# Nine expert weight blocks cast to bfloat16 in memory before they are loaded, and the core tiles spread anew

## The diff under test

Nine blocks, the w2 blocks of groups 11 to 19, are copied by DMA from their float32 place in memory to a new bfloat16 tensor in memory. These copies go into the same queue of GpSimd: four blocks behind the first two Wo blocks, two behind the third, three behind the fourth. In the ring these blocks are then loaded from the new tensor, without conversion and with 4 KB in a row per partition, behind a wait for all the casts. The table CORE is written anew: groups 7 to 10 hold 6 core tiles where they held 2, groups 11 to 18 hold 16 where they held 20. The semaphore of the casts is the one that the overflow path used for its zeroing.

```diff
-CORE = {3: (0, 1), 4: (1, 2), 5: (1, 2), 6: (1, 2), 7: (0, 1), 8: (0, 1),
-        11: (0, 1), 12: (0, 1), 13: (1, 2), 14: (1, 2), 15: (1, 2),
-        16: (1, 2), 17: (1, 2), 18: (1, 2)}
+CORE = {3: (0, 1), 4: (1, 2), 5: (1, 2), 6: (1, 2), 7: (0, 2), 8: (0, 2),
+        9: (0, 1), 10: (0, 1), 11: (1, 1), 12: (1, 1), 13: (1, 1), 14: (1, 1),
+        15: (1, 1), 16: (1, 1), 17: (1, 1), 18: (1, 1)}
+CAST = [EX0 + 2 * g + 1 for g in range(11, 20)]
+CAST_PARTS = [CAST[0:4], CAST[4:6], CAST[6:9]]
...
+    wb = nc.dram_tensor("wb", [len(CAST), 2, 128, 4096], BF16, kind="Internal")
...
+    def wbq(blk, q):
+        return wb.ap()[CAST.index(blk), q // 2, :,
+                       (q % 2) * 2048:(q % 2) * 2048 + 2048]
...
-    f_zero = sem("o_zeroed")
+    f_zero, n_cast = s_cast, 16 * 4 * len(CAST)
...
+        def cast(blocks):
+            for blk in blocks:
+                for q in range(4):
+                    e.dma_start(two(wbq(blk, q)), wsrc(blk, q)).then_inc(s_cast, 16)
...
         block("E", WO[1], WO0 + 1)
+        cast(CAST_PARTS[0])
         e.wait_ge(s_q, 20)
         block("S", WO[2], WO0 + 2)
+        cast(CAST_PARTS[1])
         e.wait_ge(s_hn, 16)
         e.wait_ge(s_kv, 16)
         block("B0", WO[3], WO0 + 3)
+        cast(CAST_PARTS[2])
         e.wait_ge(s_w, 16)
         block("C0", DN[0], DN0)
...
                 w, ld = HALF[what]
+                if what[0] in CAST:
+                    e.wait_ge(s_cast, n_cast)
                 for q in range(2):
-                    e.dma_start(two(w[:, q * 2048:(q + 1) * 2048]),
-                                wsrc(what[0], 2 * what[1] + q)).then_inc(ld[q][0], 16)
+                    if what[0] in CAST:
+                        src, dst = wbq(what[0], 2 * what[1] + q), w
+                        e.dma_start(dst[:, q * 2048:(q + 1) * 2048],
+                                    src).then_inc(ld[q][0], 16)
+                    else:
+                        e.dma_start(two(w[:, q * 2048:(q + 1) * 2048]),
+                                    wsrc(what[0], 2 * what[1] + q)
+                                    ).then_inc(ld[q][0], 16)
```

More of the change, by code:

```diff
@@ L392, in build_nc @@
     s_scat = sem("scattered")
+    s_cast = sem("cast")
     s_lx = [sem(f"rows_in{i}") for i in range(4)]
@@ L1721, in gpsimd @@
         with e.If(reg > 0):
-            n = 0
+            n = n_cast
             for r0 in range(MAIN, ROWS, 128):
```

## What the kernel has to compute

```python
q, k, v = x @ Wq.T + bq, x @ Wk.T + bk, x @ Wv.T + bv
sq, sk = elu(q) + 1, elu(k) + 1
kv = einsum('bhsd,bhse->bhde', sk, v)
attn = einsum('bhsd,bhde->bhse', sq, kv) / (norm + 1e-6)
x = layernorm(x + attn @ Wo.T)

h = x @ down_w + down_b
topv, topi = top_k(softmax(x @ router_w + router_b - cost), 2)
gate = softmax(topv)
# per token, its two experts, gated
y  = sum_k gate[k] * (gelu(gelu(h) @ w1[topi[k]] + b1) @ w2[topi[k]] + b2)
y += 0.1 * (gelu(gelu(h) @ shared_w1 + b) @ shared_w2 + b)
out = layernorm(x + y @ up_w + up_b + gelu(x) @ core_w + core_b)
```

## Where the time went without the edit

| what | before |
|---|---|
| median of three runs | 1205.29 us (1202.38 to 1205.41) |
| the profiled execution's own time | 1199.97 us |
| its span (the slowest core) | 1198.2 us |
| TensorE matmul busy | 1056.5 us (88%) |
| chain that ended last: TensorE / DMA | 58% / 28% |
| software DMA queue | 146.82 MB, 76.0% of 16 engines |
| hardware DMA queue | 38.25 MB, 9.8% |
| memory read / written | 291.73 MB / 27.53 MB |

### One profiled run, no edit

How to read it: one execution, slowest core, us unless ns; L and a number is a source line. 1 busy time by engine, 2 the same in 40 slices (tenths; PEclk the granted TensorE clock), 3 DMA queues, 4 the chain that set the end, 5 groups by cost and what they waited for, 6 DMA issues and landing times.

```text
span 1198.2 us, 19540 instructions; the slowest of 8 cores (1181.1 to 1198.2 us)
## 1 busy us (share of the span) xinstructions
PE 1056.5 (88%) x7106; PEld 591.1 (49%) x7106; DVE 434.0 (36%) x731; ACT 281.4 (23%) x487; POOL 216.6 (18%) x292
## 2 busy tenths in 40 slices
PE   5899998998999799798899798877978877878896
PEld 2344443343444335356688565433556766653442
DVE  0343434446668683016421122211211111202467
ACT  0111132442223254237211011111111111111235
POOL 7000100000001100521222222111222121223300
PEclk9999999999999899899999899988999898988998
DMA  9999990407269825799999999999999999998945
GB/s 151 168 179 167 165 222 1 71 1 141 72 119 184 152 34 84 196 152 172 165 183 170 191 162 206 171 206 201 167 183 170 163 180 170 163 164 231 230 115 201
DMA packets 94103, 186.42 MB, mean 156 GB/s; under 512 B 7025, under 2 KB 11889, under 8 KB 94002
## 3 DMA queue, kind: packets, MB, share of 16 engines
q0 software_dynamic: 73216, 146.82, 76.0%
q1 hardware_dynamic: 20786, 38.25, 9.8%
HBM read 291.73 MB, written 27.53 MB: 266 GB/s over the span
## 4 chain that ended last, share of the span: by engine, by line
PE 58%; DMA 28%; DVE 5%; issue 4%; ACT 2%; another core or an unknown queue 1%; POOL 1%; DVEq 0%; POOLq 0%; ACTq 0%; SPq 0%
PE bk L142 56%; DMA rD<-wts 10%; DMA rS<-wts 7%; DMA rC<-wts 6%; DMA rA<-x 3%; DVE ms L150 2%; DVE rA L150 1%; PE bk L812 1%; DMA yd<-ms 1%; DMA ms<-yd,slt 1%; ACT rC L146 1%; DVE rA L1405 0%; ACT rB L146 0%; ACT ms L146 0%
## 5 line engine op out<-in xcount | busy, mean ns | idle before, releaser
L146 ACT ACTIVATE rC<-bk,sml 128x192 bf16<-128x192 f32 (+3 forms) x160 | 76.7, 481 | 425.4 <-PE bk L142 421.3
L142 PE MATMUL bk<-rC 128*128 128x512 bf16 (+5 forms) x928 | 158.9, 330 | 19.9 <-DMA rC<-wts 18.1
L142 PE MATMUL bk<-rD,rB 128*128 128x128 bf16 x2048 | 126.3, 226 | 28.4 <-DMA rD<-wts 27.2
L142 PEld LDWEIGHTS bk<-rD,rB 128*128 128x128 bf16 x2048 | 123.2, 102 | 34.0 <-issue 32.9
L142 PEld LDWEIGHTS bk<-rC 128*128 128x128 bf16 (+1 forms) x928 | 88.7, 101 | 84.4 <-issue 37.0
L150 DVE TENSOR_TENSOR rA<-rA,bk 128x512 f32<-128x512 f32 x64 | 43.8, 684 | 184.2 <-PE bk L142 184.2
L142 PE MATMUL bk<-rE,rC 128*128 128x512 bf16 (+1 forms) x424 | 98.9, 388 | 11.7 <-DMA rE<-wts 7.4
L142 PE MATMUL bk<-rC,rE 128*128 128x192 bf16 (+3 forms) x608 | 82.5, 293 | 2.6 <-DMA rE<-wts 2.6
L142 PE MATMUL bk<-rD,rA 128*128 128x512 bf16 x256 | 61.8, 393 | 17.7 <-DMA rA<-x 17.7
L1713 POOL DMA_DIRECT2D rC<-wts x64 | 45.8, 723 | 170.8 <-PE bk L142 170.7
L142 PEld LDWEIGHTS bk<-rE,rC 128*128 128x128 bf16 (+1 forms) x424 | 41.9, 101 | 64.5 <-issue 21.7
(11 more groups left out here) (149 smaller groups left out, 1221.5 us busy)
## 6 DMA issues: line engine op xcount, KB each, us to landing
rE<-wts POOLq DMA_DIRECT2D x76, 512.0 KB, 22.1
rC<-wts POOLq DMA_DIRECT2D x72, 512.0 KB, 26.5
rS<-wts POOLq DMA_DIRECT2D x38, 512.0 KB, 28.7
rD<-wts POOLq DMA_DIRECT2D x32, 512.0 KB, 18.8
rA<-x POOLq DMA_DIRECT2D x16, 512.0 KB, 46.9
yd<-ms SPq DMA_DIRECT2D x16, 512.0 KB, 9.3
out<-rA SPq DMA_DIRECT2D x32, 256.0 KB, 2.2
rB<-wts POOLq DMA_DIRECT2D x12, 512.0 KB, 10.8
```

Of the source, the lines that this page charges most:

```text
L142: return e.matmul(o, lt, r, start=a, stop=z, skip_group_check=skip)
L146: return e.activation(o, i, f, **kw)
```

## Expected

The prediction took the weight stream through DMA to bound about 650 to 1060 us. From 1205.41 us it took off 42 us, under a limit of about 50 us, with most casts fitting into idle DMA time: 1163 us, from 1145 to 1192 us.

## Measured

Run time went down by 2.8%.

The time fell from 1205.41 us to 1175.35 us (medians of five runs, 1202.38 to 1208.69 and 1168.13 to 1181.87); the ratio is 0.9723, with a 95% interval from 0.9688 to 0.9758, so about 33 us less by the ratio, where the two medians differ by 30 us. The profiled execution of the change took 1175.46 us, its span 1173.8 us on core 3, the slowest; before it was 1198.2 us on core 7.

What follows compares the result with a forecast made beforehand.

Steps and rivals of the forecast that it cites:

- the 42 us of the forecast: Expected gain late in the kernel, taken below a limit of about 50 us because some waits between blocks would stay.
- the ring is bound by weights: From about 650 to 1060 us the weight stream sets the pace: DMA engines full, TensorE busy 38 of 49 us.
- a load without conversion costs about half: Groups 11 to 19: a block costs 6.4 us as bfloat16, about 13.0 us converted; nine blocks save 59 us of DMA.
- floor: Most TensorE allows: about 38 us of waits after 840 us, 16 us of moved tiles, less 6.5 us earlier; about 50 us.
- a steadier clock: TensorE's granted clock, 0.92 to 1.00 before, could become steadier and give perhaps a few us more.
- The step that failed: Nine casts at about 13 us, 117 us, mostly fit where DMA share is 0.28 from 200 us, under 0.45 until 350.
- looked at the Wo blocks: Third and fourth Wo blocks queue behind four and six casts, yet land before TensorE asks, near 312 and 328 us.
- The way it named to end slower: Casts over 26 us a block; fourth Wo block and down weights some 70 us late, about 1230 us; slower chance 0.11.

## Afterwards

### Why the prediction was right, and where it was wrong

The forecast was 1163 us, from 1145 to 1192 us, and the kernel took 1175.35 us. The main cause of the gain is that nine of the blocks that the expert stage loads through its ring of weight buffers come as bfloat16 and need half the bytes from memory, in a stretch that is bound by its transfers. From the first core products to the end of the expert products the kernel took 530.2 us before and 480.8 us after, 49 us less; with a single cast block that all nine loads read, and so hardly any cost elsewhere, the kernel took 1164.13 us against 1212.1 us, 0.9608 of before. The new table of core tiles alone gave 0.9972, no difference; no run has the unconverted loads with the old table.

The main cause of the whole gain being smaller is the casts themselves. Alone, with the old table and every load still converting, they took the kernel to 1249.07 us, 1.0269 of before. In the change they put the start of the core products back by 22.7 us. 49.4 less 22.7 is 27 us, beside 24.4 us between the two profiled spans and 30 to 33 us by the timed runs; the profiled execution before, 1199.97 us, was 5 us shorter than the median of its runs.

That the time came so near the forecast is in part luck. The ring gave 7 us more than the 42 us of the forecast, and the casts took 23 us where it had nothing: two misses of opposite sign. With exactly the 42 us, less the 23 us, the time would have been about 1186 us, an estimate, still inside the range but near its end.

- That the ring is bound by weights, and that a load without conversion costs about half, was right. The forecast took 13.0 and 6.4 us for a block from the two queues' shares, a saving of 6.6 us; the runs give 7.4 us (6.5 to 8.9 us by core).
- The forecast held TensorE's waits after 840 us, 38 us of them, to be the limit, put the most that could be gained at 50 us (its "floor") and took 42 us, since some waits would remain. 14 us of waits for weights did remain there, yet the ring gave 49 us, and 56 us with a single cast. This term was taken somewhat too low. Over the whole ring the waits for weights fell by 36 us on the slowest core (64.3 to 28.1 us), and the other 13 us are TensorE's busy time (447.4 to 434.5 us), at a granted clock of 0.98 instead of 0.95; for a steadier clock the forecast had allowed "perhaps a few".
- The step that failed is the one that set the casts at 13 us each, 117 us in all, and found that most of it fits into idle DMA time at no cost. A cast from memory to memory took 19.4 us of DMA time, 175 us in all (17.7 to 19.8 us by core). The DMA share before was 0.43 from 150 to 250 us and 0.35 from 250 to 350 us, which leaves about 57 + 65 = 122 us free ahead of the down weights, issued at 343 us. Some 50 us of casts were over and stood ahead of them. TensorE waited 16.7 us for the down weights.
- The forecast looked at the Wo blocks as what could come late, and not at the transfers of another queue. The Wo blocks came nearly in time: TensorE waited for the fourth at most 2.9 us on any core, and up to 7.9 us when the change was run again on another chip. The residual rows, that is, the rows of x that VectorE adds to the attention output, are loaded by the hardware queue. Their landing took 14.0 and 14.8 us instead of 2.8 and 6.9 us, and three such waits of 14 to 17 us stand in the chain after, where before there was none. A queue of its own was no protection: the 16 engines were the same and were full.
- The way it named to end slower, memory to memory at less than half the rate of a load, was the right danger in the right place: the rate was two thirds (13.0 against 19.4 us), and the delay, 22.7 us, took nearly half of the ring's 49.4 us.

The runs speak for a backlog and not for an equal price per cast. With the last three casts left out the kernel took 1168.45 us beside 1191.8 us of the whole change on the same chip, 23 us less, and the core products started 16.6 us earlier, where a third of the delay of about 28 us would be 9 us. With the same three casts only moved behind the shared expert's first weight block, the kernel took 1184.9 us, 0.9776 of before, no gain that can be told from the change: the down weights were in time, and a wait of 28.25 us for the scatter of the routed rows came in their stead.

Why a cast takes longer than a load that converts is not settled by a run. With the casts alone the profile counts 37.75 MB more read from memory and 18.87 MB more written to it than with the new table alone. So a cast crosses the memory's side with 6.3 MB; a converting load of the same block crosses it with 4.2 MB. In 19.4 us and 13.0 us that makes 324 and 323 GB/s, and the hardware queue, which converts nothing, moved 326 GB/s in its share of the span before. These like rates speak for the memory's side, but they are sums over shares and no test.

The Trainium skill, HBM Reference, section Specifications (TRN2), gives each of two cores that share a memory domain about 358 GB/s. By it a cast would take at least 6.3 MB / 358 GB/s = 17.6 us, an estimate from that page, and nine 158 us. The 19.4 us measured here lie 10% above that estimate, so the trace is in keeping with it. No run here takes the write or the read away alone, so that the memory sets the rate stays open.

The size of the delay was not the same in both comparisons of the unaltered change. It had a ratio of 0.9723 in the first comparison and of 0.9838, interval 0.9802 to 0.9873, in the last, with the core products starting at 573.5 and 581.4 us and as long a ring (480.8 and 484.1 us). Each start is from one profiled execution. The second comparison was on another chip than the other experiments; what makes the delay differ was not tried.

### What to carry to other kernels

Work moved into idle DMA time has to be priced by the transfer that it is (here 19.4 us for a memory-to-memory cast against 13.0 us for the converting load of the same block), and summed against the free time up to the next transfer that somebody waits for, on every queue, not against the mean share. What is over is a backlog. Here one cast cost nothing that can be seen, six put the start of the core products back by 11 us and nine by about 28 us, so the last few casts were the dear ones: three of nine cost 17 us in the profiled executions and 23 us in the timed ones, with their three loads still read as bfloat16, about what those loads save in DMA time (3 x 7.4 = 22 us). To see such a loss, compare one mark in the middle of the two traces: an end-to-end gain of 33 us was 49 us won behind the mark and 23 us lost ahead of it.

### What the runs showed of the hardware

- With all cores at work, a DMA that casts from memory to memory took 19.4 us of DMA time per block of 4.2 MB float32 (17.7 to 19.8 us by core), about half as long again as the 13.0 us of a load that converts on the way to the chip; a load of the bfloat16 copy saved 7.4 us (6.5 to 8.9 us by core).
- Small loads on a queue of their own, 256 KB each, took 14.0 us instead of 2.8 us while another queue kept the engines full with casts, though at most four of them have a buffer at a time.
- The start of the core products, in one and the same program, came at 573.5 us in one comparison and at 581.4 us in another, where the expert stage behind it took alike (480.8 and 484.1 us); the ratios to the kernel before were 0.9723 and 0.9838, with intervals that do not meet.
